# A graph layer's edge sums: one gather tile of 144 fetched row by row by ScalarE

## The diff under test

Beside SyncE's tiles, one tile in every sixth period (slot 5, periods 10, 16, 22 and 28) is fetched by ScalarE, one DMA a row, spread over six periods by `ACT_ROWS`: row DMAs are issued after the group copy of a slot, five in each of slots 2 to 5 and two in slot 0, and the rest in the sixth period. GpSimd leaves these tiles out, and TensorE waits for `act_gathered` in their place. The buffer `act_hand` lies over statistics of the layer norm, which become parts of one tensor `norms`; the row numbers are loaded into `act_idx`, a part of `thr`. ScalarE waits for `hand_ones` ahead of the loop.

```diff
+ACT_Q = 5
+ACT_ROWS = ((2, 0, 5, 5, 5, 5),) * 5 + ((4, 0, 7, 7, 0, 0),)
...
+        norms = sb("norms", [P, 5 * early_tiles + 12 * TILES + 12 * SUPER])
...
+        act_hand = norms[:, 0:D + 1]
+        act_idx = thr[0:1, D + 8:D + 8 + P]
...
+        def has_act_hand(k, q, r):
+            return q == ACT_Q and r == CYCLE - 1 and not (isinstance(k, int) and (k < HAND_FIRST or k >= hand_end))
...
 # GpSimd, group()
+                if known(g, spare_end):
+                    pool.memset(act_hand[:, D:D + 1], 1.0).then_inc(hand_ones, 1)
                 for t in range(TILES):
-                    if has_hand(k, q, r) and t == HAND_T or isinstance(g, int) and g * TILES + t >= tiles:
+                    if (has_hand(k, q, r) or has_act_hand(k, q, r)) and t == HAND_T or isinstance(g, int) and g * TILES + t >= tiles:
                         continue
...
 # TensorE, sum_group()
+                by_act = has_act_hand(k, q, r)
+                if by_act:
+                    pe.wait_ge(act_gathered, 16 * P * act_use(i, r))
...
+                        elif by_act and t == HAND_T:
+                            rows = act_hand
...
 # ScalarE
             act.wait_ge(small_loaded, 64)
+            act.wait_ge(hand_ones, 2)
+            act_regs = [act.alloc_register(f"row{n}") for n in range(max(map(sum, ACT_ROWS)))]
...
+            def act_rows(k, q, i, r):
+                part = r
...
+                    first = sum(map(sum, ACT_ROWS[0:part]))
+                    if part == 0 and q == 0:
+                        act.wait_ge(act_idx_loaded, 16 * act_use(i, r))
+                        carry_waits(act)
...
+                    if q == since:
+                        n = sum(ACT_ROWS[part])
+                        act.reg_load(act_regs[0:n], act_idx[0:1, first + at:first + at + n])
+                    done = sum(ACT_ROWS[part][0:q])
+                    for n in range(done, done + ACT_ROWS[part][q]):
+                        row = act.snap(act_regs[n - at], min_val=0, max_val=N - 1)
+                        act.dma_start(act_hand[first + n:first + n + 1, 0:D], h_dram[bass.ds(row, 1), :]
+                                      ).then_inc(act_gathered, 16)
...
                 act.activation(grp[:, :], group_ps[q % 2], ACT.Copy).then_inc(grp_kept, 1)
+                if not known(k, periods):
+                    act_rows(k, q, i, r)
```

More of the change, by code:

```diff
@@ L125, in build @@
         seg_gen = sb("seg_gen", [1, segs], I32)
-        stats = sb("stats", [P, 2, SUPER, 6])
-        early_stats = sb("early_stats", [P, 2, TILES, 6])
         mv = sb("mv", [P, chunks, 2])
@@ L150, in build @@
         hand_idx = sb("hand_idx", [1, 2, P], I32)
[L151 to L154, removed]
+        norms = sb("norms", [P, 5 * early_tiles + 12 * TILES + 12 * SUPER])
+        e_mv = norms[:, 0:2 * early_tiles].rearrange("p (t k) -> p t k", k=2)
+        e_std, e_rstd, e_shift = [norms[:, k * early_tiles:(k + 1) * early_tiles] for k in (2, 3, 4)]
+        early_stats = norms[:, 5 * early_tiles:5 * early_tiles + 12 * TILES].rearrange("p (u t k) -> p u t k", u=2, k=6)
+        stats = norms[:, 5 * early_tiles + 12 * TILES:].rearrange("p (u t k) -> p u t k", u=2, k=6)
+        act_hand = norms[:, 0:D + 1]
+        act_idx = thr[0:1, D + 8:D + 8 + P]
         def early(t):
@@ L241, in build @@
         hand_gathered = sems("hand_gathered", 2)
+        act_idx_loaded = sem("act_idx_loaded")
+        act_gathered = sem("act_gathered")
         sel_steps = sem("sel_steps")
@@ L329, in from_pool @@
                 tiles = tiles - (slots - edge_tiles)
-            if q % RING == HAND_Q % RING:
-                done = sum(1 for at in (0, HAND_EVERY) if r > at or (r == at and q >= HAND_Q))
+            by_hand_in_slot = {HAND_Q % RING: ((0, HAND_EVERY), HAND_Q), ACT_Q % RING: ((CYCLE - 1,), ACT_Q)}
+            if q % RING in by_hand_in_slot:
+                uses, at_q = by_hand_in_slot[q % RING]
+                done = sum(1 for at in uses if r > at or (r == at and q >= at_q))
                 if isinstance(i, int):
-                    tiles = tiles - max(0, 2 * i + done)
+                    tiles = tiles - max(0, len(uses) * i + done)
                 else:
-                    tiles = (2 * TILES * CYCLE - 2) * i + (TILES * (2 * (HAND_FIRST + r) + groups_in_period) - done)
+                    tiles = (2 * TILES * CYCLE - len(uses)) * i + (TILES * (2 * (HAND_FIRST + r) + groups_in_period) - done)
             return 16 * tiles
@@ L339, in has_hand, with act_use @@
             return q == HAND_Q and r % HAND_EVERY == 0 and not (isinstance(k, int) and (k < HAND_FIRST or k >= hand_end))
+        def has_act_hand(k, q, r):
+            return q == ACT_Q and r == CYCLE - 1 and not (isinstance(k, int) and (k < HAND_FIRST or k >= hand_end))
+        def act_use(i, r):
+            return i + 1
+        assert sum(map(sum, ACT_ROWS)) == P and ACT_Q % RING != HAND_Q % RING and hand_end <= periods
         assert rest == 4
@@ L686, in sum_group @@
                     pe.wait_ge(gathered[q % RING], from_pool(i, r, q))
-                if known(g, HAND_FIRST * GROUPS - 1):
-                    pe.wait_ge(hand_ones, 2)
                 by_hand = has_hand(k, q, r)
@@ L692, in sum_group @@
                     pe.wait_ge(hand_gathered[buf], 16 * P * use)
+                by_act = has_act_hand(k, q, r)
+                if by_act:
+                    pe.wait_ge(act_gathered, 16 * P * act_use(i, r))
+                if known(g, HAND_FIRST * GROUPS - 1):
+                    pe.wait_ge(hand_ones, 3)
                 for v in range(RUN_TILES):
@@ L880, in _, with load_act_idx @@
             act.wait_ge(small_loaded, 64)
+            act.wait_ge(hand_ones, 2)
+            act_regs = [act.alloc_register(f"row{n}") for n in range(max(map(sum, ACT_ROWS)))]
+            def load_act_idx(k):
+                first = (k * (GROUPS * TILES) + (ACT_Q * TILES + HAND_T)) * P
+                act.dma_start(act_idx, src[bass.ds(first, P)].rearrange("(a e) -> a e", a=1)).then_inc(act_idx_loaded, 16)
+            def act_rows(k, q, i, r):
+                part = r
+                if not (isinstance(k, int) and not HAND_FIRST <= k + CYCLE - 1 - part < hand_end) and not (
+                        isinstance(k, int) and k < HAND_FIRST):
+                    first = sum(map(sum, ACT_ROWS[0:part]))
+                    if part == 0 and q == 0:
+                        act.wait_ge(act_idx_loaded, 16 * act_use(i, r))
+                        carry_waits(act)
+                    since = 0
+                    at = sum(ACT_ROWS[part][0:since])
+                    if q == since:
[6 more added lines that the diff above has]
+                                      ).then_inc(act_gathered, 16)
+                    if part == CYCLE - 1 and q == GROUPS - 1 and not (
+                            isinstance(k, int) and k + CYCLE >= hand_end):
+                        load_act_idx(k + CYCLE)
+            load_act_idx(HAND_FIRST + CYCLE - 1)
             def group(k, b, q, i, r, adds_residual):
```

## The program it belongs to

```python
h = jnp.maximum(_layernorm(x, axis=-1), 0.0)
# in the layer; src, dst: edges, seg(...) = segment sum over dst, w = eig[:, 0]
z2 = jnp.concatenate([h[src], h[dst]], axis=1)
e = z2 @ W1 + b1
mean_agg = seg(e) / jnp.maximum(deg, 1.0)[:, None]
wn = w / s[dst]                      # s = seg(|w|) + EPS
dir_av = seg(e * jnp.abs(wn)[:, None])
dir_dx = jnp.abs(seg(e * wn[:, None]) - h)
out = jnp.concatenate([h, mean_agg, dir_av, dir_dx], axis=1) @ W2 + b2
out = out * snorm_n                  # then batch norm over nodes, relu, + h
x = x + out
```

## Baseline

| what | value |
|---|---|
| median of 3 runs | 1102.85 us |
| profiled execution, its own time | 1104.42 us |
| its span in the trace | 1102.4 us |
| busy: PE / VectorE / ScalarE / GpSimd | 834.7 / 654.7 / 242.7 / 789.8 us |
| chain that ended last, largest shares | GpSimd 36%, issue 23%, PE 18%, DMA 13% |
| mean DMA rate | 156 GB/s |

### One profiled run, no edit

How to read it: one execution, slowest core, us unless ns; L and a number is a source line. 1 busy time by engine, 2 the same in 40 slices (tenths; PEclk the granted TensorE clock), 3 DMA queues, 4 the chain that set the end, 5 groups by cost and what they waited for, 6 DMA issues and landing times.

```text
span 1102.4 us, 21251 instructions
## 1 busy us (share of the span) xinstructions
PE 834.7 (76%) x5137; PEld 634.0 (58%) x5137; DVE 654.7 (59%) x1791; ACT 242.7 (22%) x464; POOL 789.8 (72%) x844
## 2 busy tenths in 40 slices
PE   2059977777777877777887887778878778778796
PEld 1027755555655666555666666656656566566575
DVE  6967755655654665655655564555555555555666
ACT  5772111111111111111111111111111111111116
POOL 6767777777777777777777777777777777777710
PEclk9999999999999898998988888998898899899998
DMA  9975544545555555554454455555555555445415
GB/s 315 351 217 163 169 120 138 156 139 147 149 149 150 148 148 148 148 147 146 123 161 129 138 150 141 148 148 148 147 149 148 148 145 146 125 134 152 140 35 232
DMA packets 106446, 171.88 MB, mean 156 GB/s; under 512 B 17726, under 2 KB 75819, under 8 KB 106315
## 3 DMA queue, kind: packets, MB, share of 16 engines
q0 software_dynamic: 39408, 107.66, 34.0%
q1 hardware_dynamic: 66089, 62.76, 18.2%
q10 hardware_dynamic: 818, 0.00, 0.0%
HBM read 156.72 MB, written 13.64 MB: 155 GB/s over the span
## 4 chain that ended last, share of the span: by engine, by line
POOL 36%; issue 23%; PE 18%; DMA 13%; DVE 4%; ACT 4%; SPq 1%; DVEq 1%; POOLq 0%; ACTq 0%
POOL ring L610 36%; DMA ring<-h_rows,idx 12%; PE bank L704 7%; PE bank L728 3%; PE bank L721 3%; ACT y_t L920 2%; PE bank L714 2%; PE bank L759 1%; DMA xh<-in_x 1%; PE bank L715 1%; DVE early_stats L976 1%; ACT y_t L838 1%; PE bank L761 1%; ACT ring L859 1%; DVE acc L1119 0%
## 5 line engine op out<-in xcount | busy, mean ns | idle before, releaser
L610 POOL DMA_INDIRECT ring<-h_rows,idx x765 | 729.7, 954 | 237.6 <-issue 226.4
L704 PE MATMUL bank<-ring,sel 128*64 128x257 f32 x1556 | 235.9, 422 | 210.8 <-DMA ring<-h_rows,idx 181.4
L1119 DVE TENSOR_TENSOR acc<-acc,bank 128x189 f32 x416 | 145.8, 351 | 297.0 <-PE bank L715 176.0
L704 PEld LDWEIGHTS bank<-ring,sel 128*64 128x64 f32 x1556 | 108.3, 144 | 283.6 <-issue 164.5
L887 ACT ACTIVATE grp<-bank 128x257 f32<-128x257 f32 x208 | 80.5, 387 | 775.3 <-PE bank L715 772.7
L728 PE MATMUL bank<-acc,w 128*128 128x182 f32 (+2 forms) x840 | 156.3, 333 | 0.0
L721 PE MATMUL bank<-acc,w 128*128 128x182 f32 (+2 forms) x840 | 152.5, 335 | 1.5 <-DVE acc L1135 1.3
L721 PEld LDWEIGHTS bank<-acc,w 128*128 128x128 f32 x840 | 141.3, 207 | 2.0 <-DVE acc L1135 1.9
L728 PEld LDWEIGHTS bank<-acc,w 128*128 128x128 f32 x840 | 139.5, 205 | 0.1
L714 PE MATMUL bank<-ident,grp 128*128 128x128 f32 x416 | 99.3, 324 | 12.7 <-DVE acc L1119 12.6
L1134 DVE TENSOR_TENSOR bank<-spread_b,bank 128x364 f32<-128x364 f32 (+2 forms) x105 | 56.2, 535 | 83.1 <-PE bank L721 77.9
(11 more groups left out here) (108 smaller groups left out, 621.3 us busy)
## 6 DMA issues: line engine op xcount, KB each, us to landing
acc<-first_sums SPq DMA_DIRECT2D x34, 819.0 KB
ring<-h_rows,idx POOLq DMA_INDIRECT x765
raw<-h_rows SPq DMA_DIRECT2D x640, 1.0 KB
thr<-h_rows SPq DMA_DIRECT2D x640, 1.0 KB
xh<-in_x SPq DMA_DIRECT2D x12, 512.0 KB, 11.5
h_rows<-y_t SPq DMA_DIRECT2D x12, 512.0 KB
h_rows_sb<-h_rows SPq DMA_DIRECT2D x33, 182.0 KB
out<-xh SPq DMA_DIRECT2D x11, 512.0 KB
```

The costliest lines, as they stand in the source:

```text
L610: pool.indirect_dma_start(out=to[:, 0:D], out_offset=None, in_=h_dram, in_offset=bass.IndirectOffsetOnAxis(ap=idx[:, b, q * TILES + t:q * ...
L704: last = pe.matmul(group_ps[q % 2][u * COLS:(u + 1) * COLS, :], sel[:, q % 2, t, :], rows, start=(v == 0), stop=(v == RUN_TILES - 1), tile ...
L1119: dve.tensor_tensor(to, to, turned[:, :, u, 0:SEL].rearrange("p h (v n) -> p v h n", v=SUMS), ALU.add).then_inc(added, 1)
```

## A guess before measuring

GpSimd's gathers were taken to bound the loop: 1102.85 - 4 x 1.25 = 1097.85 us, plus half a microsecond for disturbances, gave 1098.3 us, range 1095 to 1107 us.

## Measured

The edit hardly moved the run time (-0.24%).

The changed kernel takes 1101.66 us, the median of 20 runs (1099.96 to 1104.67), beside 1104.57 us for 20 runs of the kernel before: a ratio of 0.9976, 95% interval 0.9968 to 0.9984. By the ratio that is 2.65 us faster (1.8 to 3.5); the two medians lie 2.91 us apart. The profiled execution took 1100.29 us, with a span of 1098.5 us.

The account below looks back on a forecast made before the run.

Parts of the forecast that it names:

- GpSimd sets the pace: Steady part of the loop: GpSimd's gathers set the time; its waits for TensorE come to 6.1 us in 630 us.
- disturbances: Added half a microsecond, the wait for `hand_ones` at the loop's start among them.
- A gather is worth 1.25 us: GpSimd's loop: a gather costs 0.95 us plus a 0.30 us issue gap; four fewer save 4 x 1.25 us.
- What follows the last gather stays as it is: To the kernel's end: a gather less is 1.25 us less of the path that sets the end; no tail term.
- ScalarE has the time: Loop slots: ScalarE idles 3.7 us a slot; five rows take 2.8 us after the copy, so the next is seldom late.
- The rival, SyncE held up by ScalarE's rows: Loop: ScalarE's 64 rows a cycle each delay SyncE's by 0.06 us or more; end near 1115 us; slower 0.13.

## Looking back

### Why the prediction had the direction and too large a size

The forecast was that GpSimd sets the pace, that four gathers less save 4 x 1.25 = 5.0 us, that disturbances cost 0.5 us, and that the kernel so falls from 1102.85 to 1098.3 us, by 4.55 us. Measured: 1104.57 to 1101.66 us, a ratio of 0.9976, 2.65 us (1.8 to 3.5). The main cause of the gain is what was forecast, GpSimd's four gathers: with these left out and no rows fetched in their place, the kernel took 1099.56 us beside 1102.70 us, by the ratio of 0.9966 3.7 us less (2.3 to 5.1). The main cause of the shortfall, as the traces show it, is 1.6 to 1.7 us lost behind the last gathers, which no term of the sum held. Of the 3.4 us by which the measured time lies above the forecast, half is the base: the kernel before took 1104.57 us in 20 runs, and the forecast started from 1102.85 us in 3.

**A gather is worth 1.25 us: right.** With 28 gathers added to the kernel before, it became 34.3 us slower (32.5 to 36.2), 1.23 us a gather. In the traces the stream of gathers, from the start of period 3's first to that of the last, takes 943.2 to 945.8 us before and 937.2 to 939.9 us changed, 5.6 us apart on the means of three traces each; within a kernel it varies by more than 2 us, so this agrees with 5.0 us and does not sharpen it. The gap of 0.30 us between two gathers belongs to the price: by their reported 0.95 us alone the 28 gathers would have cost 26.7 us. The Trainium skill, in Perfetto Trace Analysis, GPSIMD Engine Instruction, advises timing a GpSimd instruction by start-to-start spacing rather than by its reported duration. The trace agrees, with 1.25 us between starts and 1.23 us at the end.

**What follows the last gather stays as it is: this step failed.** The prediction took a gather less for 1.25 us less of the path that sets the end. So it carried the 5.0 us to the end of the kernel without a look at the tail, the time from the last gather's start to the end; its 0.5 us for disturbances was no price of that. From the fourth group from the end on, the path goes through TensorE, VectorE and ScalarE, not GpSimd, and there TensorE's clock counts. In all three traces of the changed kernel a stretch at the lower clock (1.2 GHz) falls on that group: its four matmul steps take 4.53 to 4.54 us instead of 2.92 us, and the tail is 52.0 us each time. In the three traces before, the steps take 2.92 us and the tail is 50.2 to 50.4 us. Inside the loop such stretches are absorbed, since GpSimd is the slower one there: the trace before has many of them, a granted clock of 0.93 on the mean, and GpSimd waits for TensorE for 6.1 us in all from 380 to 1010 us. The sum with this term is -5.0 + 1.65 = -3.35 us, within the measured 1.8 to 3.5.

**Why the stretch falls there stays open.** In one trace each, the tail was 50.4 us with the gathers left out and no rows fetched by ScalarE, 50.7 us with the rows fetched and all gathers kept, and 50.3 us with the rows cut otherwise over the periods, so that the register loads were shorter. So neither half of the change did it by itself in these traces; with one trace of each, a stretch that comes in some executions only is not excluded. TensorE was busy for 2.92 of the five us ahead of the fall, and for as long in the kernel before, where none followed. From 20 to 15 us ahead of that group's first product the granted clock was 0.66 to 0.67 in the three traces of the changed kernel and 1.00 in the three before; but with the gathers left out it was 0.50 there, and no fall followed on the group. The traces show that the stretch returns in the changed kernel, and what it costs, not what places it. No run tried to hold the clock up there.

**ScalarE has the time: true for the rows, not for the register loads.** Five rows take 1.80 us, less than the 2.8 us estimated from SyncE's; that estimate, 24.13 us for 43 rows, holds two of SyncE's own loads of row numbers as well. But the prediction had no term for ScalarE's load, of 22 row numbers (18 in every sixth period), which comes in one piece in slot 0 of a period. From the timeline of ScalarE in the changed kernel (start us, us, what, idle before):

```profile
682.60 0.39 ACT L938 ACTIVATE grp<-bank 128x257 f32<-128x257 f32 x1 [1.67 <-PE bank L736]
686.81 1.64 ACTq L925 DMA_DIRECT2D norms<-h_rows  x4
688.57 0.47 ACT L953 ACTIVATE h_blk<-bank 128x364 f32<-128x364 f32 x1 [5.59 <-issue]
688.94 0.38 ACT L938 ACTIVATE grp<-bank 128x257 f32<-128x257 f32 x1
```

Between the first two lines a load of 18 numbers holds ScalarE for 4.04 us; `h_blk` is copied only after 5.59 us without work, and the next group's copy queues behind it. TensorE waits 16.4 us in all for these copies from 380 to 1010 us, yet GpSimd's wait for TensorE only goes from 6.1 to 7.6 us. With ScalarE's rows added and every gather kept, the ratio was 1.0005 (0.9993 to 1.0016): no cost that can be told from zero, and less than 1.8 us. With the loads shortened, TensorE's wait fell to 0.5 us and the ratio was 0.9971 (0.9958 to 0.9983), not clearly apart from the changed kernel's 0.9979 on the same chip.

**The rival, SyncE held up by ScalarE's rows: did not come.** SyncE's parts of 43, 43, 42 and 43 rows took 21.08, 24.13, 23.75 and 20.89 us before and 20.97, 24.20, 23.72 and 20.93 us after. (Its price does not add up as it was written: 4 us in each of eight cycles, less 10 us, makes 22 us and an end near 1120 us. The 1115 us come out only if the 0.8 us that SyncE has in hand in each cycle are taken off too.) The Trainium skill, in DMA: Bandwidth & Descriptors, Issuing engines are not separate DMA queues, says that issuing from several engines saves only sequencer time, as all DMAs share the same 16 engines. The trace agrees as far as it goes: the rows moved to ScalarE took its time, and the DMA rate stayed at 157 GB/s after 156.

**A smaller loss lies outside the span.** In 44 runs of the kernel before, the time is 1.8 to 2.1 us longer than the span from the first to the last instruction. In 11 of 33 runs of the changed kernel it is 2.7 to 3.0 us longer, which makes 0.3 us on the mean of all 33. Such runs came in 5 of 12 with the rows fetched and every gather kept (2.4 to 2.9 us), in 2 of 12 with the rows cut otherwise, and in none of 12 without the rows. So it comes with ScalarE's rows. Three traces are of such runs, and each shows a 16 KB transfer on the queue that the profile calls instruction, starting 1.8 us behind the last instruction; the other seven show none. What calls for it was not tested. With this term the sum is -3.05 us; the last 0.4 us to -2.65 us is within the scatter.

### What to carry to other kernels

Work taken from the pacing engine pays only up to the point where another engine takes over the pace; look for that point in the chain near the end and price what follows by itself. When rows are addressed by registers, count the load of the registers as well as the DMAs, and cut the lists so that every load begins at a multiple of four words; here that freed ScalarE and TensorE, and the kernel's time did not clearly change, since GpSimd set the pace. A gain of a few us on a kernel whose runs scatter by several wants several traces of each version, since a single pair mixes the effect with that scatter.

### What the runs showed of the hardware that was not expected

A load of row numbers from SBUF into ScalarE's registers depends on where its list begins. 22 registers took 1.85 to 1.88 us at offsets of 0, 44 and 88 words, and 4.86 to 4.94 us at 22 and 66; 18 registers at offset 110 took 4.04 us. With every list beginning at a multiple of four words and having such a length, 24 registers took 1.67 us, 20 took 1.43 and 16 took 1.19. SyncE's 16-register loads show the same in the changed kernel: about 0.99 and 1.24 us at offsets 0 and 16, 3.3 to 3.7 us at 43, 59, 86 and 102.

A stretch at TensorE's lower clock came back at the same place of the program, the fourth group from the end, in three traces of one kernel on different executions, with tails of 51.98, 51.98 and 52.01 us. In seven traces of the other versions, the kernel before among them, none fell there, with tails of 50.2 to 50.7 us.

Some executions of the kernels with ScalarE's rows took about 1 us more outside the span of their instructions, 2.7 to 3.0 us in place of 1.8 to 2.1 in the changed kernel. In the three traces of such executions a 16 KB transfer on the instruction queue ran behind the span.
